# A transformer's MLP two slots later beside causal attention and experts, with the gates of a chunk in four places

**Profile.** The page is one execution under the profiler, slowest core; times in us unless marked ns, Lnnn a source line. Parts: engine busy times, 40 slices in busy tenths (PEclk is TensorE's granted clock), DMA queues, the critical chain, the costliest instruction groups (busy, mean ns, idle before and its releaser), DMA issues. The chain is left out here.

```text
span 2573.2 us, 44204 instructions
## 1 busy us (share of the span) xinstructions
PE 2466.7 (96%) x17038; PEld 1221.6 (47%) x17038; DVE 1765.0 (69%) x2997; ACT 1732.6 (67%) x3068; POOL 318.3 (12%) x498
## 2 busy tenths in 40 slices
PE   5999999999999999999999999999999999999986
PEld 2444444444444444444444444555565555556565
DVE  5888888888988888888889613344344444444465
ACT  1788888888888888888888834556555555454543
POOL 0100100101101001001000000111111111111121
PEclk6999999999999999999999999999999999999988
DMA  6221211302202212112111110000000000000000
GB/s 171 80 69 42 89 39 33 105 22 50 89 23 49 89 48 79 50 33 93 36 25 24 31 28 26 13 13 13 13 13 21 13 21 13 21 1 9 1 9 25
DMA packets 54289, 104.35 MB, mean 41 GB/s; under 512 B 8208, under 2 KB 29872, under 8 KB 51888
## 3 DMA queue, kind: packets, MB, share of 16 engines
q1 hardware_dynamic: 54080, 101.52, 13.8%
HBM read 56.90 MB, written 43.55 MB: 39 GB/s over the span
## 5 line engine op out<-in xcount | busy, mean ns | idle before, releaser
L413 ACT ACTIVATE prob<-pair 128x512 f32<-128x512 f32 x2048 | 1111.3, 595 | 230.0 <-PE pair L485 192.5
L323 DVE TENSOR_REDUCE blk_max<-pair 128x2 f32<-128x1024 f32 x512 | 626.1, 1223 | 167.8 <-PE pair L475 151.4
L498 PE MATMUL pair<-prob,v_pad 128*32 128x256 f32 x8192 | 655.0, 391 | 6.7 <-ACT prob L413 0.6
L326 DVE TENSOR_REDUCE blk_max<-pair 128x16 f32<-128x1024 f32 x512 | 621.5, 1214 | 0.0
L475 PE MATMUL pair<-k_stack,q_stack 34*128 34x512 f32 x2048 | 518.4, 463 | 24.1 <-DMA q_stack<-z_scr 12.7
L485 PE MATMUL pair<-q_stack,k_stack 34*128 34x512 f32 x2048 | 530.0, 453 | 0.2
L485 PEld LDWEIGHTS pair<-q_stack,k_stack 34*128 34x128 f32 x2048 | 239.8, 184 | 262.0 <-ACT prob L413 214.2
L475 PEld LDWEIGHTS pair<-k_stack,q_stack 34*128 34x128 f32 x2048 | 208.2, 186 | 256.6 <-issue 174.3
L498 PEld LDWEIGHTS pair<-prob,v_pad 128*32 128x32 f32 x8192 | 161.3, 108 | 302.6 <-issue 161.5
L1366 ACT ACTIVATE hid<-pair,w_g 128x512 f32<-128x512 f32 x128 | 88.0, 688 | 275.3 <-PE pair L1536 274.1
L1536 PE MATMUL pair<-gated,w_h 128*128 128x512 f32 x512 | 230.2, 594 | 0.0
(11 more groups left out here) (189 smaller groups left out, 2377.8 us busy)
## 6 DMA issues: line engine op xcount, KB each, us to landing
q_stack<-q_scr SPq DMA_DIRECT2D x64, 256.0 KB
k_stack<-k_scr SPq DMA_DIRECT2D x64, 256.0 KB
q_scr<-X SPq DMA_DIRECT2D x7, 2048.0 KB, 6.8
k_scr<-X SPq DMA_DIRECT2D x14, 1024.0 KB, 10.6
X<-in_xT SPq DMA_DIRECT2D x8, 512.0 KB, 4.8
o_scr<-oT SPq DMA_DIRECT2D x256, 16.0 KB
inv<-r_scr SPq DMA_DIRECT2D x16, 256.0 KB, 3.3
o_in<-o_scr SPq DMA_DIRECT2D x16, 256.0 KB, 3.8
```

The lines of the kernel that those rows point to most:

```text
L323: dve.tensor_reduce(blk_max[:, u % 2, heads, q, 0], max_ps[half][:, :].rearrange("p (e k) -> p e k", e=2), AX_X, ALU.max).then_inc(max_tak ...
L326: dve.tensor_reduce(blk_max[:, u % 2, heads, q, 1:NBLK], max_ps[half][:, :].rearrange("p (e n k) -> p e n k", e=2, k=KBLK), AX_X, ALU.max) ...
L413: act.activation(prob[:, tile % 2, h, :], ring[bank_of(("s", tile * G + h))][:, :], ACT.Exp, scale=SCALE0).then_inc(exp_done, 1)
L498: mm = pe.matmul(acc[32 * h:32 * h + 32, cols], v_pad[g % 2][:, tile, h, :], prob[:, tile % 2, h, cols], start=(tile == 0 and half == 0), ...
```

**Starting point.**

| | before |
|---|---|
| time, median of 3 runs | 2575.02 us (2574.21 to 2576.12) |
| time of the profiled execution | 2574.96 us |
| span of its profile | 2573.2 us |
| mean granted TensorE clock | 0.984 |
| TensorE (PE) matmuls busy | 2466.7 us, 96% |
| VectorE (DVE) busy | 1765.0 us, 69% |
| ScalarE (ACT) busy | 1732.6 us, 67% |
| GpSimd (POOL) busy | 318.3 us, 12% |
| gate matmuls (L1526), first and last start | 1492.1 and 2390.4 us |

**Reference program.**

```python
x = LN(x + attn0(x))   # 16 heads of width 8, softmax over all 1024 keys
x = LN(x + mlp0(x))    # below
x = LN(x + attn1(x))   # one head of width 128, causal
x = LN(x + moe1(x))    # soft mixture of 16 experts with 16 slots each
# mlp0, hidden width 512:
h = silu(x @ w1.T * s1) * (x @ w2.T * s2)
h = gelu(h @ h1.T * g1)
h = gelu(h @ h2.T * g2)
return h @ w3.T * s3
# attn1
scores = (x @ qk) @ x.T / sqrt(128); attn = softmax(causal(scores)); return attn @ x @ ov
# moe1
xn = LN(x) * gamma + beta; logits = unit(xn) * scale @ unit(mu)
slot_in = softmax(logits over tokens).T @ xn
slot_out = gelu(slot_in @ w1 + b1) @ w2 + b2
return softmax(logits over slots) @ slot_out
```

**Modification.** The MLP now runs two slots later against the rest of the step: slot j of a chunk is i - 2, so its chunks begin at i = 2 and i = 6. Of the four gates of a chunk, 0 and 1 stand in slot j = 3 of the chunk before (both ahead of its downward product), 2 and 3 in j = 0, each in a place of its own. Before, gates 0 and 1 stood together, and so did 2 and 3, all in j = 0. The hidden outputs are spread as 0, 1 | 2, 3, 4 | 5, 6, 7 over j = 0 to 2 (before: 0 | 1, 2, 3 | 4, 5, 6 | 7). The projection, the front norm and the transposition of the next chunk's input come one slot j earlier. The pieces of a batch are made at i = 7 (0 and 2), i = 0 (4), i = 3 (1 and 3) and i = 4 (5) instead of i = 5, 6, 7 and 1, 2, 3. On VectorE, `unit(f, 1)` moves ahead of the other work of slot 4 but the softmax maxima. `fill_order` and GpSimd's order follow the same plan and are left out below.

```diff
@@ -788,31 +788,48 @@
     return (b, i - 1) if i else (b - 1, NT - 1)
 
 
+SHIFT = 2
+
+
+def chunk_at(s, i):
+
+
+    t = (s + 1) * NT + i - SHIFT
+    return t // QT, t % QT
+
+
+def has_mlp(c, j):
+    return is_chunk(c) or (j == 3 and is_chunk(c + 1))
+
+
...
         @block.vector
         def _(dve):
@@ -1254,18 +1279,25 @@
             for s in range(-1, B + 3):
                 m, b, f, k = s + 1, s, s - 1, s - 2
                 for i in range(NT):
-                    c, j = 2 * m + i // QT, i % QT
+                    c, j = chunk_at(s, i)
                     if j == 0 and is_chunk(c - 1):
                         take_down(c - 1)
                     if is_batch(b):
                         softmax_top(b, i)
+                    if j == 0 and is_chunk(c - 1) and not is_chunk(c):
+                        back_sum(c - 1)
+                    if j == 1 and is_chunk(c - 1) and is_chunk(c):
+                        back_norm(c - 1)
+                    if i == 4 and is_batch(f):
+                        unit(f, 1)
+                    if j == 2 and is_chunk(c) and is_chunk(c + 1):
+                        front_norm(c + 1)
                     if j == 0 and is_chunk(c):
-                        for n in range(2):
-                            gate(c, n)
-                    if j == 1 and is_chunk(c - 1):
-                        back_norm(c - 1)
-                    if j == 3 and is_chunk(c) and is_chunk(c + 1):
-                        front_norm(c + 1)
+                        gate(c, 2)
+                    if j == 3 and is_chunk(c + 1):
+                        gate(c + 1, 0)
+                    if j == 1 and is_chunk(c) and is_chunk(c + 1):
+                        front_sum(c + 1)
                     if s == -1 and i == 1:
                         dve.wait_ge(mu_step, 2)
                         dve.tensor_scalar(mu_sum[:, :], slot_ps[:, 0:2], TINY, None, ALU.max).then_inc(mu_step, 1)
@@ -1296,8 +1328,6 @@
                         copy_slots(k)
                     if i == 3 and is_batch(f):
                         guard_norms(f, 1)
-                    if i == 4 and is_batch(f):
-                        unit(f, 1)
                     if i == 4 and is_batch(k):
                         keep_own(k)
                     if i == 5:
@@ -1323,15 +1353,14 @@
                             for h in range(2):
                                 col_norm(f, h)
                     if j == 0 and is_chunk(c):
-                        for n in range(2, 4):
-                            gate(c, n)
-                    if j == 2 and is_chunk(c) and is_chunk(c + 1):
-                        front_sum(c + 1)
-                    if i == 6 and is_batch(f):
-                        col_max(f, 1)
+                        gate(c, 3)
+                    if j == 3 and is_chunk(c + 1):
+                        gate(c + 1, 1)
                     rb, ri = before(b, i)
                     if is_batch(rb):
                         residual(rb, ri)
+                    if i == 6 and is_batch(f):
+                        col_max(f, 1)
                     if i == 3 and is_batch(f):
                         for q in range(2):
                             row_max(f, q)
@@ -1342,9 +1371,11 @@
                             add_combined(k, q)
                     if i == 7 and is_batch(b):
                         unit(b, 0)
-                    if j == 0 and is_chunk(c - 1):
+                    if j == 0 and is_chunk(c - 1) and is_chunk(c):
                         back_sum(c - 1)
-                    if j == 1 and is_chunk(c + 1) and c > 0:
+                    if j == 0 and is_chunk(c - 1) and not is_chunk(c):
+                        back_norm(c - 1)
+                    if j == 0 and is_chunk(c) and is_chunk(c + 1) and c > 0:
                         divide(c + 1)
 
...
         @block.scalar
@@ -1455,24 +1486,24 @@
 
             for s in range(-1, B + 2):
                 m, b, f, k = s + 1, s, s - 1, s - 2
-                mlp = is_batch(m)
                 for i in range(NT):
-                    c, j = 2 * m + i // QT, i % QT
+                    c, j = chunk_at(s, i)
+                    mlp, ahead = is_chunk(c), is_chunk(c + 1)
                     tb, ti = before(b, i)
                     if is_batch(tb):
                         copy_turned(tb, ti)
-                    if is_batch(b) and not mlp:
+                    if is_batch(b) and not has_mlp(c, j):
                         exps(b, i)
-                    if mlp:
-                        if j == 0:
-                            for n in range(2):
-                                gate_silu(c, n)
-                        else:
-                            gelu(c, (None, 1, 4, 7)[j])
-                    if mlp and i >= 5:
-                        copy_piece(m, 2 * (i - 5))
-                    if is_batch(b) and 1 <= i <= 3:
-                        copy_piece(b, 2 * (i - 1) + 1)
+                    if mlp and j == 0:
+                        gate_silu(c, 2)
+                    if mlp and j in (1, 2):
+                        gelu(c, 3 * j - 1)
+                    if ahead and j == 3:
+                        gate_silu(c + 1, 0)
+                    if is_batch(m) and i == 7:
+                        copy_piece(m, 0)
+                    if is_batch(b) and i in (0, 3, 4):
+                        copy_piece(b, {0: 4, 3: 1, 4: 5}[i])
                     if i in (1, 4) and is_batch(f):
                         copy_x(f, i // 4)
                     if i == 3 and is_batch(k):
...
-                    if mlp:
-                        if j == 0:
-                            for n in range(2, 4):
-                                gate_silu(c, n)
-                        elif j < 3:
-                            gelu(c, (None, 2, 5)[j])
-                    if s == -1 and i == 5:
-                        den.correct(act, B - 1)
                     if i == 1 and is_batch(k):
                         for q in range(2):
                             copy_disp(k, q)
                     if i == 7 and is_batch(f):
                         copy_comb(f, 1)
-                    if is_batch(b) and mlp:
-                        exps(b, i)
+                    if is_batch(m) and i == 7:
+                        copy_piece(m, 2)
+                    if is_batch(b) and i == 3:
+                        copy_piece(b, 3)
                     if i == 1 and is_batch(k):
                         for q in range(2, 4):
                             copy_disp(k, q)
+                    if i == 7 and is_batch(f):
+                        for q in range(2, 4):
+                            copy_comb(f, q)
+                    if is_batch(b) and has_mlp(c, j):
+                        exps(b, i)
                     if i == 3 and is_batch(f):
                         for q in range(2):
                             row_exps(f, q)
                     if i == 6 and is_batch(f):
                         col_exps(f, 1)
-                    if i == 7 and is_batch(f):
-                        for q in range(2, 4):
-                            copy_comb(f, q)
-                    if mlp:
-                        if j < 3:
-                            gelu(c, (0, 3, 6)[j])
-                        elif is_chunk(c + 1):
+                    if mlp and j == 0:
+                        gelu(c, 0)
+                        gelu(c, 1)
+                    if mlp and j == 1:
+                        gelu(c, 4)
+                    if mlp and j == 2:
+                        if ahead:
                             copy_x1T(c + 1)
+                        gelu(c, 7)
 
...
         @block.tensor
         def _(pe):
@@ -1691,26 +1730,26 @@
 
             for s in range(-1, B + 2):
                 m, b, f, k = s + 1, s, s - 1, s - 2
-                mlp = is_batch(m)
                 for i in range(NT):
-                    c, j = 2 * m + i // QT, i % QT
+                    c, j = chunk_at(s, i)
+                    mlp, ahead = is_chunk(c), is_chunk(c + 1)
                     if is_batch(b):
                         scores(b, i)
                     tb, ti = before(b, i)
                     if is_batch(tb):
                         turn_probs(tb, ti)
-                    if mlp:
-                        if j == 0:
-                            for n in range(2):
-                                gates(c, n)
-                        else:
-                            hidden(c, (None, 1, 4, 7)[j])
-                        if j == 2 and is_chunk(c + 1):
-                            project(c + 1)
-                        if i >= 5:
-                            make_piece(m, 2 * (i - 5))
-                    if is_batch(b) and 1 <= i <= 3:
-                        make_piece(b, 2 * (i - 1) + 1)
+                    if mlp and j == 0:
+                        gates(c, 2)
+                    if mlp and j in (1, 2):
+                        hidden(c, 3 * j - 1)
+                    if ahead and j == 3:
```

(139 more changed lines are left out.)

**Estimate beforehand.** The prediction took TensorE to bound the kernel from about 1492 us on, so only its idle time could be won. 17 + 10 - 8 + 3 = 22 us, 2575 to 2553 us, range 2540 to 2571.

**After the run.** The kernel needs nearly the same time, 0.3% more.

The changed kernel takes 2583.05 us (median of 10 runs, 2580.1 to 2586.16) against 2575.44 us before (10 runs, 2571.1 to 2577.2): the ratio is 1.003, with a 95% interval of 1.0021 to 1.0038. It is slower by 7.6 us. The profiled execution took 2584.47 us, with a span of 2582.7 us, 9.5 us longer than that of before.

The account below looks back on a forecast made before the run.

Parts of the forecast that it names:

- The terms of the gain: TensorE idle time won in the second part: 17 us at gates, 10 us at xu transposes, 3 us in the tail.
- the tail: Last batch: half a chunk of MLP work moves into its first two slots, partly filling idle time; 3 us gained net.
- making xu, the routing's input scaled to unit length, earlier: Transposes of xu wait 12.7 us in 8 stalls; VectorE writing it right behind the softmax maxima wins 10 us.
- The gates' term: Gate matmuls, idle 20.8 us before them: four separate places put other matmuls between, winning 17 us.
- the term for new waits: First hidden matmul waiting for gate 3's bank, and causal attention pieces right before their scores: 0.5 us a chunk, 8 us lost.
- The rival: Shorter distance from back norm to pieces, scores, exponentials stalls TensorE about 4 us in 8 batches: 2582 us; slower given 0.08.

**Why the prediction was wrong.**

The forecast was 2553 us, 22 us faster; measured were 2583.05 against 2575.44 us, slower by 0.3% (interval 0.21 to 0.38%).

- **The cause of the outcome.** Two pieces of VectorE work stood in the wrong place of its order for the new schedule. The copy of the expert slots came behind the next chunk's front sum, which waits for a projection of the same slot: 1.98 us of TensorE in each of 5 batches. The row maxima of the expert logits came behind a gate's product, the causal attention's finish and token statistics; they began 2.4 us after the end of the logits (before, 1.1 us ahead of it), while TensorE had only a gate of 1.88 us to do where a hidden product of 3.6 us had been: 1.68 us in 5 batches and 5.53 us once. With the copy moved alone the kernel took 2563.3 us, with the maxima moved alone 2560.57 us (2563.35 us when run again), with both 2548.79 us, 1.0% below the kernel before (2575.68 us on that chip). So the reordering of MLP and gates was worth about 27 us, and these two places cost 34 us, more than all of it. In the profiles 20.7 of the 34 us are idle time of TensorE, and 14.0 us are busy time, about what the low clock behind the stops explains.
- **The terms of the gain held but for the tail.** The forecast took 17 us from placing the four gates apart, 10 us from making xu, the routing's input scaled to unit length, earlier, and 3 us from the tail, 30 us. The waits for xu are shorter by 10.4 us (12.7 to 2.3). The kernel with both moves is 26.9 us faster than the kernel before. No run separates the shift by two slots from the new places of the gates; the split rests on the waits.
- **The gates' term was right, though the waits show only half of it.** TensorE's idle time before gate matmuls is shorter by 9.7 us (20.8 to 11.1), and 7.7 us more lie in its busy time. A gate matmul's record lasts 0.59 us, and in an unbroken row the next one starts 0.43 us after it, so a wait under 0.16 us shows as busy. Before, 83 gate matmuls started 0.45 to 0.59 us after the gate matmul in front of them; with both moves 25 do. If each moment is counted for the matmul that began first, the gates hold 124.4 us before and 116.7 with both moves, which is almost the whole difference of the two kernels' busy time (2466.7 and 2458.9 us). That makes 17.4 us for the gates, as forecast. Of the idle time that stays, 3.4 us stand before the very first gate, and 6.0 of the 7.7 us of waits for a SiLU are seven waits before 1700 us, where little causal or expert work lies between the gates.
- **The step that failed** is the term for new waits, put at 0.5 us a chunk, 8 us in all. It looked for them where the MLP meets itself (the bank of gate 3 in front of the first hidden product) and at the pieces. Those are small: between 1700 and 2400 us neither a gate nor a transposition into a piece's bank makes TensorE wait over 0.3 us, 3.4 us together. The waits came at the expert products, which the change does not touch: it moved the front sum ahead of their slot copy, put a gate's product ahead of the row maxima and made the TensorE work in front of the combine product shorter. Together with the downward product of batch 1 they are 24.0 us, three times the term.
- **The clock was missing from the sum.** The forecast took TensorE's full clock as given, since it held from 1495 to 2454 us before. In the profile after, 23.9 us between start and last batch are at half clock, worth up to 12 us, and TensorE's busy time is 14.0 us longer than in the kernel with both moves (2472.9 against 2458.9 us); that kernel has none from its first batch to its last (in the tail the changed kernel has 3 us more of it). The account roughly closes: 17.4 + 10.4 us won, 24.0 + 14.0 us lost, 10 us slower, where the profile is 9.5 us longer.
- **The rival was wrong in its place.** The other way that the forecast considered had the late pieces of the causal attention stop TensorE about 4 us a batch and gave 2582 us. Its time was met, but not its mechanism: up to the last batch no piece and no score product makes TensorE wait over 0.3 us, and the one wait for the back norm, 5.3 us in the last batch, was 5.7 us before.
- **The tail.** The last batch, from its first score product to the end, took 125.5 us before and 140.7 after, since half a chunk of MLP now lies in it:

```profile
2442.00:2582.70 140.70, 106.82 (x571) 82.14 (x570) 80.54 (x311) 57.54 (x123) 29.67 (x34) 0.86 0.05 16
```

  Before, TensorE was busy 90.23 us in those 125.5. It does 16.6 us more in 15.2 us more: 1.4 us of idle time filled, less than the 3 us of the forecast.

The Trainium skill, page "PSUM — Partial Sum Buffer", section "Engine vs sequencer instructions", states that the queues of ScalarE and VectorE are strict FIFO. The trace agrees: the slot copy, whose input was long there, began at 1968.24 us, behind a sum that had waited 2.42 us.

**What to carry to other kernels.**

When work moves by some slots against other work, check on each engine the instruction that now stands behind one that waits in the same slot, above all small copies of stages that the change leaves alone: two such places outweighed a gain of 27 us. Count also what the engine that sets the pace does between a producer and its consumer, and when the engine of the chain between them gets to it: 3.6 us of cover became 1.9 us, and the maxima came over 3 us later against their logits. Price a new stop of TensorE above its length where the engine ran at full clock (here 34 us for 21 us of idle time), and take the verdict from several executions, since the clock part varies between them.

**What the runs showed of the hardware.**

- Stops of 1.98 us in a stream of matmuls that kept TensorE busy 96% were followed by half clock for 3.41 or 6.83 us behind four of five stops in one program, behind two of five in another and none of five in a different execution of that same program. Stops of 2.77 to 3.13 us (14.2 us in 5) were followed by it three times of five. Stops of 1.68 us never were, five in the changed kernel and five in the one with the slot copy moved. Two short stops close together (1.06 and 1.51 us within 4.5 us, kernel before, once a batch) never were. So the length of a stop alone does not decide it; what else does was not isolated.
- The Trainium skill, page "TensorE: Matmul & The Clock Gate", section "What's actually happening", says that the number of matmuls run at the low clock at a kernel's start differs from run to run of one kernel. The runs here show such a variation in mid-kernel: one program, 2557.51 us and 2568.05 us in two executions, and three half-clock stretches in one profile where another has none.
- In the second part ScalarE loaded its activation tables 152 times after against 147 before, 1.28 us each. One such load, from 1747.05 us, stands between the exponentials and the SiLU that ended the 5.53 us stop; how far others delay TensorE was not followed. The five more loads do not explain the loss, since the kernel with both moves has 152 of them as well.
